# Cross attention scores by row groups, with a new order of work

### What is the reference?

```python
# layer 0, cross (layers 1 to 3 have the same scores)
q = (h @ w_q + b_q).reshape(B, L, H, D)                  # H = 16, D = 8
kv = (ctx @ w_kv + b_kv).reshape(B, Lc, 2, H, D)         # Lc = 77
k, v = kv[:, :, 0], kv[:, :, 1]
scores = jnp.einsum('bqhd,bkhd->bhqk', q, k) / sqrt(D)
top_s, top_i = jax.lax.top_k(scores, TOPK)               # layer 1 alone, TOPK = 16
attn = jax.nn.softmax(scores, axis=-1)
o = jnp.einsum('bhqk,bkhd->bqhd', attn, v)
x = x + gate * (o @ w_co + b_co)
```

### Which lines change?

Context keys: KCB keeps, for all four layers at once, 4 heads a row group of 32 rows, so that a score block reads 32 rows of queries and keys instead of 128 (columns as before). The mask's row of ones is there in each row group too. The order puts a tile's next score block directly behind the one before it if that is ready within a slack. The evicting engine of the transposed blocks comes from a table (EX_ON_V, a bit for each block); the window keys of two tiles are evicted by VectorE, in one instruction. Three tiles have three exponential buffers instead of two. The costs and ranks by which the order is found are new, and with them the order of every engine.

```diff
@@ -72,6 +72,7 @@
 
 
 GROUP_ROWS = P // G
+GROUP_HEADS = GROUP_ROWS // D
 SLOTS = H // G
 PADDED = SLOTS * P
 
...
@@ -224,7 +225,8 @@
         if s == TOPK16:
             finds.append([("tkend", u), ("keep", u, blocks[-1])])
         lag = TK_LAGS.get(s, TK_LAG)
-        return sum(finds[:lag], []) + with_sums(items, s, lambda n: sum(finds[n + lag:n + lag + 1], []))
+        pair = 2 if s in CTX_OF else 1
+        return sum(finds[:lag], []) + with_sums(items, s, lambda n: [] if n % pair else sum(finds[n + lag:n + lag + pair], []))
     maxima = maxima_of(u)
     ends = [[("m", u, half), ("mT", u, half)] for half in range(2)]
     half = len(maxima) // 2
...
@@ -258,11 +260,11 @@
 
 STACKS = [(n, BOTH, pair) for pair in range(1, H2) for n in ("kstack", "qstack")]
 
-ASIDE = [("v", BOTH), ("mod", 1), ("mod", 2), ("mod", 3), ("cn",), ("cnx",), ("cT",), ("ck",), ("kb", 0), ("cv",), ("kb", 1)] \
+ASIDE = [("v", BOTH), ("mod", 1), ("mod", 2), ("mod", 3), ("cn",), ("cnx",), ("cT",), ("ck",), ("kb", 0), ("cv",), ("kb", 1), ("kb", 2), ("kb", 3)] \
     + [("gate", i) for i in range(NGB)]
 ALONE = ("mod", "cn", "cnx", "cT", "ck", "cv", "kb", "gate")
 
-AFTER = {"cT": ("cnx",), "ck": ("cT",), "cv": ("cT",), "cnx": ("cn",)}
+AFTER = {"cT": ("cnx",), "ck": ("cT",), "cv": ("cT",), "cnx": ("cn",), "kb": ("ck",)}
 
 NEEDS = {"ln": ("proj", "down"), "lnx": ("ln",), "hT": ("ln", "lnx"), "k": ("hT",), "ks": ("hT",), "q": ("hT",),
          "qs": ("hT",), "v": ("hT",), "stack": ("k", "ks", "q", "qs"), "kstack": ("stack",), "qstack": ("stack",),
...
@@ -343,7 +345,7 @@
         if name == "tk":
             before[x] += [last[n] for n in ("q", "k") if n in last]
             if x[2] >= PQ_SLOTS[b]:
-                within[x].append(("S", blocks[u, x[2] - PQ_SLOTS[b]], "T"))
+                within[x].append(("S", ("ex", u) + item_range(s)[x[2] - PQ_SLOTS[b]], "T"))
         if name == "keep":
             after = ("tk", u, x[2] + 1) if x[2] < NBLOCKS[s] - 1 else ("tkend", u)
             within[x] += [("P", after, "V"), ("P", ("tk", u, x[2]), "S")]
...
@@ -428,8 +432,9 @@
                               free[e] + TABLE_LOAD * (e == "S" and table_of(queue[0][0]) not in (None, table)))
                   for (b, e), queue in queues.items() if queue}
         first = min(starts, key=starts.get)
-        b, e = min((be for be in starts if be[1] == first[1] and starts[be] <= starts[first] + SLACK),
-                   key=lambda be: rank(queues[be][0][0]))
+        mated = [be for be in starts if mate(be[1], be[0]) and first[1] == "T" and starts[be] <= starts[first] + MATE_SLACK]
+        b, e = mated[0] if mated else min((be for be in starts if be[1] == first[1] and starts[be] <= starts[first] + SLACK),
+                                          key=lambda be: rank(queues[be][0][0]))
         start = starts[b, e]
         x, k = queues[b, e].pop(0)
         if e == "S":
...
@@ -482,27 +487,30 @@
 FILL_PART = 0.5
 FILL_MOST = 160
 
-LAG = 1
+LAG = 4
 SKEW = 2
-SLACK = 0.007
-KIND_RANK = {'k': 0.111, 'pv': 0.295, 'tk': -0.086, 'kstack': -0.37, 'stack': 0.098, 'q': 0.255, 'ln': -0.45, 'v': 0.531, 'proj': -0.162, 'm': -0.012, 'down': -1.422, 'oT': 0.115, 'hb': -0.036, 'ex': 0.017, 'mT': 0.176}
-HASTE = 2.963
+SLACK = 0.069
+MATED, MATE_SLACK = 0.217, 0.954
+KIND_RANK = {'k': -0.224, 'pv': 0.295, 'tk': -0.086, 'kstack': -0.833, 'stack': -0.362, 'ln': -0.88, 'v': 0.575, 'm': -0.012, 'down': -1.16, 'hb': -0.634, 'ha': 0.303, 'save': -0.97, 'oT': 0.193, 'q': -0.074, 'ex': 0.005}
+HASTE = 2.987
 STACK_RANK, STACK_HASTE = 0.014, 1.035
-ASIDE_RANK = 0.464
-RANK = [[0.194, 1.324, 0.495, 1.516],
-        [0.011, 0.681, -0.357, 0.353],
-        [-0.837, 0.681, -0.038, -0.067],
-        [1.608, -0.551, -0.12, -0.271],
-        [1.257, 1.191, 1.298, -0.25],
+ASIDE_RANK = 0.442
+RANK = [[0.194, 1.317, 0.495, 1.516],
+        [0.658, 0.25, -0.28, 0.116],
+        [-0.281, 0.679, 0.251, -0.224],
+        [1.575, -0.721, -0.239, -0.825],
+        [0.566, 1.443, 1.278, -0.185],
         [-0.096, 1.739, 0.004, 0.709],
         [0.691, 1.103, -0.065, 0.64]]
 NO_BANK = ("ln", "lnx", "cn", "cnx", "stack", "m", "tkend", "keep", "kb", "out", "ex", "pv", "save")
 
 
+EX_ON_V = [[0, 0, 0, 0], [2, 11, 10, 14], [10, 14, 10, 10], [0, 8, 0, 0], [7100], [7], [1]]
+WINDOW_ON_V = {'q': [0, 0, 0, 0], 'k': [1, 0, 0, 1]}
 def reader(x):
 
     if x[0] in ("q", "k"):
-        return "V" if x[1][0] in FULL or len(x) > 2 and x[2] else "S"
+        return "V" if x[1][0] in FULL or x[1][0] == WINDOW and WINDOW_ON_V[x[0]][x[1][1]] else "S"
     if x[0] in ("kstack", "qstack"):
         return "V" if x[1][0] == SELF2 and x[2] else "S"
     return "S" if x[0] in ("hT", "ck", "mT", "tk", "onT", "ha") else "V"
...
@@ -510,14 +518,15 @@
 
 def item_reader(x):
 
-    return "V" if x[1][0] not in (SELF0, TOPK16) and block_of(x) % 2 else "S"
+    (s, b), n = x[1], block_of(x)
+    return "V" if EX_ON_V[s][b] >> n & 1 else "S"
 
 
 BANKS = 6
 OUTPUTS = 2
 
 RING = [5] + [4] * (NS - 1)
-PQ_SLOTS = [4] + [2] * (NS - 1)
+PQ_SLOTS = [4] + [3] * (NS - 1)
 (PE_ORDER, DVE_ORDER, ACT_ORDER, POOL_ORDER, SP_ORDER), BANK_OF, FILL = program()
 ITEMS = [x for x in PE_ORDER if x[0] == "ex"]
 OWN_ITEMS = [[x for x in ITEMS if x[1][1] == b] for b in range(NS)]
...
@@ -608,7 +618,7 @@
         ctx_rstd = sb("ctx_rstd", [LC, 2])
         ctxT = sb("ctxT", [P, 3, LC])
         ctx_k = sb("ctx_k", [P, NCTX, LC])
-        KCB = sb("KCB", [P, 2, H, LC])
+        KCB = sb("KCB", [P, NCTX, GROUP_HEADS, LC])
         ctx_V = sb("ctx_V", [LC, NCTX, H * VW])
 
 
...
@@ -938,12 +949,9 @@
                     c = x[1]
                     if c == 0:
                         pool.wait_ge(emptied_by_scalar.sem, emptied_by_scalar[("ck",)])
-                    for b in range(NS) if c > 1 else ():
-
-                        s = (CROSS0, TOPK16)[c - 2]
-                        pool.wait_ge(filled.sem, filled[("tk", (s, b), NBLOCKS[s] - 1)])
-                    pool.tensor_tensor(KCB[:, c % 2, :, :], ctx_k[:, c, :].unsqueeze(1).broadcast_to([P, H, LC]),
-                                       col("head", 0, H).unsqueeze(2).broadcast_to([P, H, LC]), ALU.mult)\
+                        pool.wait_ge(s_group, 1)
+                    pool.tensor_tensor(KCB[:, c, :, :], ctx_k[:, c, :].unsqueeze(1).broadcast_to([P, GROUP_HEADS, LC]),
+                                       group_heads[:, :].unsqueeze(2).broadcast_to([P, GROUP_HEADS, LC]), ALU.mult)\
                         .then_inc(s_blocks, 1)
                 if x == ("gate", 0):
                     late_constants()
...
@@ -1318,15 +1328,15 @@
                            .then_inc(empty, 1)
                 if name in ("q", "k") and x[1][0] == WINDOW:
                     (s, b), i = x[1:]
-                    for j in range(HB[s]):
-                        slot = i * HB[s] + j
-                        frm, bias = src[:, j * SH:(j + 1) * SH], col(f"{name}1", slot)
-                        if name == "q":
-                            ins = dve.tensor_scalar(QP[:, b, slot, :], frm, bias, None, ALU.add)
-                        else:
-                            dve.wait_ge(s_scaled, 4)
-                            ins = dve.tensor_scalar(KP[:, b, slot, :], frm, -SCALE, bias, ALU.mult, ALU.add)
-                    ins.then_inc(empty, 1)
+                    slots = slice(i * HB[s], (i + 1) * HB[s])
+                    frm = src[:, :].rearrange("p (j q) -> p j q", q=SH)
+                    bias = col(f"{name}1", i * HB[s], HB[s]).unsqueeze(2).broadcast_to([P, HB[s], SH])
+                    if name == "q":
+                        dve.tensor_tensor(QP[:, b, slots, :], frm, bias, ALU.add).then_inc(empty, 1)
+                    else:
+                        dve.wait_ge(s_scaled, 4)
+                        dve.scalar_tensor_tensor(out=KP[:, b, slots, :], in0=frm, scalar=-SCALE, in1=bias, op0=ALU.mult,
+                                                 op1=ALU.add).then_inc(empty, 1)
                 if name in ("q", "qs", "k", "ks") and x[1][0] == SELF2 and len(x) == 2:
 
                     b = x[1][1]
...
@@ -1576,16 +1586,16 @@
                         if n == 0:
                             pe.wait_ge(emptied_by_scalar.sem, emptied_by_scalar[("q", x[1])])
                             pe.wait_ge(s_blocks, c + 1)
-                        blocks = to[:, 0:CB[s] * LC].rearrange("p (h t k) -> p t h k", h=HI[s], t=TQ[s])
+                        blocks = to[:, 0:CB[s] * LC].rearrange("p (h k) -> p h k", h=HI[s])
+                        r = slice(n * GROUP_ROWS, (n + 1) * GROUP_ROWS)
                         masked = s == CROSS2
                         if masked:
                             pe.wait_ge(s_const, 1)
-                            pe.matmul(blocks[:, 0], ones_row[:, :], cmask[:, :].unsqueeze(1).broadcast_to([1, HI[s], LC]),
+                            one = slice(n * GROUP_ROWS, n * GROUP_ROWS + 1)
```

(46 more changed lines are left out.)

### What did one profiled run look like?

One profiled execution on the slowest core, in us unless ns is written; L12 is line 12 of the kernel. 1 busy time (PEld: TensorE's weight loads), 2 busy tenths in 40 slices (PEclk: granted clock), 3 DMA queues, 4 the chain that ended last, 5 costly groups with the idle time before them and its releaser, 6 DMA issues.

```text
span 328.4 us, 8385 instructions; the slowest of 8 cores (325.5 to 328.4 us)
## 1 busy us (share of the span) xinstructions
PE 295.9 (90%) x3039; PEld 197.7 (60%) x3039; DVE 216.0 (66%) x855; ACT 204.2 (62%) x566; POOL 95.4 (29%) x140
## 2 busy tenths in 40 slices
PE   7699969999999889999899998976997999888786
PEld 3257636556576568777666775543696767634442
DVE  5748979598950342665899878997169987533142
ACT  5381545868589759996597876745343358527442
POOL 5001327420310160031664376357346000000110
PEclk9978979999999999999999999998599999999999
DMA  6799000000000000000000000000000000000000
GB/s 143 246 304 332 3 3 1 3 2 3 4 2 4 2 1 2 3 2 2 1 3 1 4 2 3 1 1 0 2 2 1 2 0 3 3 0 2 1 0 10
DMA packets 2891, 9.06 MB, mean 28 GB/s; under 512 B 597, under 2 KB 1826, under 8 KB 2466
## 3 DMA queue, kind: packets, MB, share of 16 engines
q1 hardware_dynamic: 2760, 8.48, 8.5%
q10 hardware_dynamic: 90, 0.04, 0.0%
HBM read 8.40 MB, written 0.07 MB: 26 GB/s over the span
## 4 chain that ended last, share of the span: by engine, by line
PE 61%; DVE 23%; ACT 6%; issue 4%; POOL 3%; DMA 1%; DVEq 0%; ACTq 0%; POOLq 0%
PE bank L1434 14%; PE outputs L1730 5%; PE bank L1678 5%; PE bank L1586 5%; PE bank L1547 4%; PE bank L1450 4%; PE bank L1626 3%; PE outputs L1745 3%; DVE mmax L1349 3%; PE bank L1486 3%; DVE left L1374 3%; PE bank L1640 2%; DVE left L1176 2%; PE bank L1572 2%; DVE top L1368 2%
## 5 line engine op out<-in xcount | busy, mean ns | idle before, releaser
L894 POOL TENSOR_TENSOR rstd<-veps,half_neg 128x1 f32<-128x1 f32 x27 | 15.1, 559 | 148.6 <-DVE veps L1162 148.6
L1450 PE MATMUL bank<-spread_out 128*128 128x512 bf16 (+14 forms) x219 | 55.9, 338 | 1.3 <-ACT ada_then_heads L1062 0.6
L1349 DVE TENSOR_REDUCE mmax<-bank 128x1 f32<-128x512 f32 x64 | 40.5, 682 | 10.3 <-PE bank L1547 10.1
L1356 DVE TENSOR_REDUCE shift<-bank 128x4 f32<-128x308 f32 (+2 forms) x56 | 28.0, 517 | 19.8 <-PE bank L1586 13.6
L997 ACT ACTIVATE PT<-bank 128x512 f32<-128x512 f32 x64 | 34.8, 605 | 9.9 <-PE bank L1678 9.6
L1096 ACT ACTIVATE PQ_others<-bank,shift 128x77 f32<-128x77 f32 (+1 forms) x144 | 33.5, 343 | 7.6 <-DVE shift L1377 4.7
L1096 ACT ACTIVATE PQ<-bank,shift 128x77 f32<-128x77 f32 (+2 forms) x96 | 29.4, 398 | 11.2 <-DVE shift L1356 5.3
L1450 PEld LDWEIGHTS bank<-spread_out 128*128 128x128 bf16 x219 | 21.5, 103 | 17.1 <-issue 2.7
L999 ACT ACTIVATE PT<-bank 77x512 f32<-77x512 f32 (+2 forms) x44 | 26.0, 603 | 8.9 <-PE bank L1434 8.9
L1586 PE MATMUL bank<-KCB,QC 128*128 128x308 f32 x80 | 27.2, 438 | 2.5 <-ACT QC L1072 1.2
L1252 DVE COPY PT<-bank 77x512 f32<-77x512 f32 (+2 forms) x28 | 19.0, 682 | 11.5 <-PE bank L1434 8.4
(11 more groups left out here) (161 smaller groups left out, 617.5 us busy)
## 6 DMA issues: line engine op xcount, KB each, us to landing
W<-in_w SPq DMA_DIRECT2D x1, 1920.0 KB, 26.0
ada_then_heads<-in_ada SPq DMA_DIRECT2D x1, 1664.0 KB, 10.8
Wg<-in_raw SPq DMA_DIRECT2D x1, 1088.0 KB, 19.9
rows<-in_row SPq DMA_DIRECT2D x1, 896.0 KB, 16.8
context_then_hidden<-in_wc SPq DMA_DIRECT2D x1, 512.0 KB, 14.0
rope<-in_rope SPq DMA_DIRECT2D x1, 512.0 KB, 22.2
vrows<-in_vrow SPq DMA_DIRECT2D x1, 448.0 KB, 12.7
W<-in_w SPq DMA_DIRECT2D x1, 384.0 KB, 20.2
```

The source lines that it names most:

```text
L1349: dve.tensor_reduce(mmax[:, b, t, h:h + 1], src[:, :], AX, ALU.max).then_inc(empty, 1)
L1356: dve.tensor_reduce(shift[:, b, n % PQ_SLOTS[b], 0:CB[s]], src[:, 0:CB[s] * KEYS[s]].rearrange("p (i k) -> p i k", i=CB[s]), AX, ALU.min)\
L1450: pe.matmul(to[:, 0:n], operands[:, 0:P], operands[:, 0:n], start=True, stop=True)
```

### How long did it take before?

| what | value |
|---|---|
| measured time, median of 3 | 333.54 us (333.42 to 926.21) |
| the profiled execution's own time | 330.24 us |
| its span on the slowest core | 328.4 us |
| granted TensorE clock, mean of a core | 0.969 to 0.984 |
| TensorE busy / VectorE / ScalarE / GpSimd | 295.9 / 216.0 / 204.2 / 95.4 us |
| chain that ended last: TensorE / VectorE / ScalarE | 61% / 23% / 6% |

### What was predicted before the run?

It took the middle as bound by how four tiles' chains mesh on TensorE, ScalarE and VectorE; 3 to 4 us of overlap, 1 in the tail and 2 to 3 from the new order made about 7: 333.5 - 7 = 326.5 us, range 320.5 to 333.

### Faster or slower?

New time over old: 0.962, so faster.

The kernel with the change takes 319.24 us (median of 4, 319.13 to 319.39) against 333.48 us before: a ratio of 0.962, 95% interval 0.957 to 0.967. That is 14.2 us less, twice the 7 us forecast, and 1.3 us under the low end of the stated range. In some executions one core or a whole die ran at a lower granted clock and the time was over 1.5% longer; the ratios here leave these out, two of the four runs with 32-row products in the old order, and six of ten and one of four of the two kernels without the pairing rule.

The account below looks back on a forecast made before the run.

Parts of the forecast that it names:

- The middle is bound by how four chains mesh, not by TensorE's rate: Mid-run: chains of four token tiles bind; TensorE and ScalarE are full at 80-120 us, VectorE fuller at 200-240 us.
- Overlapping blocks take 6 to 9 us from TensorE: Cross scores: neighbouring 32-row blocks overlap, saving some 0.3 us for each of 20 to 30 blocks, 6 to 9 us.
- 3 to 4 us of that reach the end: About half of 80 score passes lie where TensorE is full, so 3 to 4 us reach the end; none where VectorE binds.
- In the tail, 1 us: From 280 us, one tile left: scores of two stages become ready together, 0.5 us each, 1 us gained.
- Buffers, table, merged eviction and early keys: 2 to 3 us: New order: third exponential buffer, eviction table, merged window-key eviction, context keys without late GpSimd copy; together 2 to 3 us.
- overlap fails and pairs delay the transposes, 336.5 us: Row groups don't overlap; paired score blocks delay transposes, 30 times 0.1 us, ending at 336.5 us; no chance of its own.

### Why was the prediction right in direction and half in size?

**The main cause is the new order, not the row groups.** With the score products put back to all 128 rows in the new order, so that none overlap, the kernel took 318.98 us; with the whole change it takes 319.24. (The scores are then sums over four row groups, other values, but VectorE and ScalarE are as busy.) The 32-row products in the old order were slower than the kernel before, by 1.6%. So the 14 us come from all that is not the row groups, and most of it from the order, by two things found together. Taking out the rule that puts a tile's next score block directly behind the last costs 8.6 us with 128-row products (327.59 us). Going back to the old ranks under the new rule, table and row groups costs 23 us (342.69 us, slower than the 333.5 before). Neither the new ranks alone nor the rule alone with the old ranks reaches the gain. The eviction table, which says for each transposed block whether VectorE or ScalarE evicts it, is worth 2 us (321.26 us with evictions by parity).

**"The middle is bound by how four chains mesh, not by TensorE's rate."** Right, and more so than I used. Before, the chain that ended last ran over VectorE's top-k search from 206 to 226 us, and yet VectorE was idle for 9.5 of 44 us around it; after, for 7.0 of 45. The step from the last top-k copy to SELF2's first scores shrank from 31 to 24 us: three tiles had their MLP behind that copy before, two after (48 and 32 of its first products), which left TensorE 22.4 us of work there instead of 28.3 and VectorE 20.4 instead of 25.1.

**"Overlapping blocks take 6 to 9 us from TensorE."** Right: the score products took 25.7 us with 128 rows and 17.3 with 32, in the same order; six passes in a row took 1.82 and 0.80 us. Two blocks in a row saved 0.23 us in most places and up to 0.5.

**"3 to 4 us of that reach the end."** Wrong; at the slowest core none does, and at the median core less than 1 us, the tail in it (314.3 to 315.7 us with 32 rows, 315.7 to 316.4 with 128). In the stretch where TensorE is full the overlap brought 1.4 us, from 60 to 140 us of the run, and nothing more up to 190. Then a cost on which I had put no price took 1.9 to 2.2 back: in the top-k stretch TensorE's granted clock fell to 0.92 with 32 rows, where it stayed at 1.00 with 128, and each core stood 6.8 to 10.2 us at 1.2 GHz between 120 and 300 us, against 0 to 3.4. The Trainium skill, "TensorE: Matmul & The Clock Gate", section Part 1, says that the default state is throttled and activity releases it; idle time alone does not explain these runs, as with 32-row products in the old order the clock of the slowest core fell at 184 us, where TensorE had been busy for 6.11 of 6.50 us. That 32-row products held the clock less well is what both pairs of runs with one order show (17.1 against 10.2 us at 1.2 GHz in the old one); what in them does it is not shown. A second cost without a price is small in the new order, which has 2 lone blocks, and large elsewhere: a block of 32 rows between products of other shapes costs 0.2 to 0.35 us more than one of 128 rows, and the old order has 22. With 10 lone blocks, without the pairing rule, the 32-row kernel took about 334 us and the 128-row one 327.6.

**"In the tail, 1 us."** Right: side by side, the 128-row run loses 1.1 us to the 32-row one in the last two stages, where one tile is alone.

**"Buffers, table, merged eviction and early keys: 2 to 3 us."** This is the term that failed, as it lumped the new order in with them and was five times too small. The table is 2 us, the third buffer nothing (318.17 us with two), and the order that I had given no line of its own is most of the 14. A change that replaces every rank of a static order is a new schedule; rows of the old order show how much slack there is (VectorE's 9.5 idle us in the stretch that it binds), not how much of it a new one finds.

**The rival, "overlap fails and pairs delay the transposes, 336.5 us".** Overlap did not fail. But row groups outside the new order did cost time, by lone blocks and the clock and not by this rival's mechanism: about 338 us in the old one.

Open: which moves of the order do it. The rule helps with no overlap to gain, and the ranks were tried only as a whole; that they suit each other because both were chosen together is argued, not shown. The new ranks and the rule on the steps of the kernel before weren't run, and the merged window eviction and the early keys weren't tried alone, so a part of the 14 us may be theirs.

### What carries over to other kernels?

Put a "smaller" operation into the old order, and the old operation into the new order, before crediting either: here the first was slower than before and the second had the whole gain. 32-row products paid here only where several stood directly together; alone between 128-row products each lost 0.2 to 0.35 us. Look at the granted clock after such an edit: in both orders it was lower with them. Where an order is found from ranks and costs, its constants are part of the kernel: an edit of the steps without new ranks can lose more (23 us) than the edit saves (8 us of TensorE).

### What was unexpected of the hardware?

- A lone 32-row fp32 block of 308 columns between 128-row transposes: start to start 0.59 instead of 0.44 us ahead of it, and 0.72 instead of 0.52 behind it.
- The clock fell to 1.2 GHz for 17.1 us on all eight cores with 32-row products in the old order, on the slowest core right behind 6.50 us in which TensorE was busy for 6.11; with 128 rows in the same order the longest piece was 10.2 us.
- Same order, 32 instead of 128 rows in the score products alone: 6.8 to 10.2 instead of 0 to 3.4 us at 1.2 GHz on a core between 120 and 300 us, with core spans of 313 to 317 us in the two.
- Three blocks together in three row groups: 0.80 us, against 1.82 us with 128 rows.
